# A graph-attention layer: VectorE unpacks the adjacency bits straight from PSUM, with three places for signs

## The edit

Both halves of a supertile are transposed into one PSUM bank, side by side, and VectorE's `unpack` reads that bank as int32 through a strided view; ScalarE's `copy_bits` and the buffer `bits` are gone. The first `turn` of a supertile waits until the `unpack` of the one before has read the bank. The signs get a third place. One `turn` moves from ahead of the first granule into it.

```diff
--- before.py
+++ after.py
@@ -54,6 +54,7 @@
     GR = 2 * NC
     NG = NB * GR
     LEAD = 3
+    SB = 3
     NA = 3
     BYTES = 0x78787878
 
@@ -81,12 +82,9 @@
         ring = sb("ring", [P, SLOTS * PT * JC], i32)
         slots = ring[:, :].rearrange("p (s t j) -> p s t j", s=SLOTS, t=PT)
         gen_adj = ring[:, 0:N]
-        signs = sb("signs", [P, 2 * PT * JC], fp8)
-        signs_p = signs[:, :].rearrange("p (b t j) -> p b t j", b=2, t=PT)
+        signs = sb("signs", [P, SB * PT * JC], fp8)
+        signs_p = signs[:, :].rearrange("p (b t j) -> p b t j", b=SB, t=PT)
         packs = sb("packs", [P, 2 * 512], u16)
-        bits = sb("bits", [P, 2 * JT * 64], u16)
-        bits16 = bits[:, :].rearrange("p (n t r m) -> p n t r m", n=2, t=JT, r=16)
-        bits32 = bits[:, :].bitcast(i32).rearrange("p (n w) -> p n w", n=2)
         nibbles = sb("nibbles", [P, 2 * JT * 32], i32)
         nibble = nibbles[:, :].rearrange("p (h t w) -> p h t w", h=2, t=JT)
         below = sb("below", [P, (JT + NA) * 256])
@@ -168,7 +166,7 @@
         acc = [[bank[2], bank[3]], [bank[4], bank[5]]]
         pk = bank[6]
         tr = bank[7][:, :].bitcast(fp16)
-        tr_u = bank[7][:, :].bitcast(u16)
+        tr_bits = bank[7][:, :].bitcast(i32).rearrange("p (q t r) -> p t r q", q=2, t=JT)
         wT_b, sdT_b, mean_b, rows_b = bank[3], bank[4], bank[3], [bank[2], bank[5]]
 
 
@@ -178,7 +176,6 @@
         packed = sem("packed")
         pack_copied = sem("pack_copied")
         turned = sem("turned")
-        bits_in = sem("bits_in")
         nibbles_done = sem("nibbles_done")
         below_act, below_dve = sem("below_act"), sem("below_dve")
         neg_ready, pos_ready = sem("neg_ready"), sem("pos_ready")
@@ -400,9 +397,9 @@
 
                 piece = b * NC * SLOTS + c * SLOTS + s
                 act.wait_ge(adj_in[s], b * NC * 16 + c * 16 + 16)
-                wait(act, packed, piece - 1)
+                wait(act, packed, piece - (SB - 1))
                 act.sem_inc(act_waits, 1)
-                nc.scalar.activation(signs_p[:, s % 2], slots[:, s], ACT.Sign, bias=minus_half,
+                nc.scalar.activation(signs_p[:, piece % SB], slots[:, s], ACT.Sign, bias=minus_half,
                                      saturate=False).then_inc(signed, 1)
 
             def copy_pack(half, q):
@@ -411,13 +408,6 @@
                 wait(act, turned, half - 1)
                 nc.scalar.activation(packs[:, bass.ts(q, 512)], pk[:, :], ACT.Identity,
                                      bias=half_top).then_inc(pack_copied, 1)
-
-            def copy_bits(half, n, q):
-                act.wait_ge(turned, half + 1)
-                wait(act, nibbles_done, (half - q) - 2 if isinstance(half, int) else half - (q + 2))
-                nc.scalar.activation(bits16[:, n, :, :, 2 * q:2 * q + 2],
-                                     tr_u[:, 0:512].rearrange("p (t r m) -> p t r m", t=JT, r=16),
-                                     ACT.Copy).then_inc(bits_in, 1)
 
             for g in range(XG):
                 tiles = bass.ts(g, XT)
@@ -453,7 +443,6 @@
                 .then_inc(exps, 1)
             nc.scalar.activation(row_f[:, :, 1], stat[:, 5, :], ACT.Exp, scale=ALPHA - 1)\
                 .then_inc(exps, 1)
-            copy_bits(0, 0, 0)
             fast = is_fast(act)
             with act.If(fast == 1):
                 def halves_hi(g):
@@ -510,7 +499,7 @@
                         halves_hi(c + 1)
                     packing = b * GR + (i + LEAD)
                     signing = b * GR + (i + LEAD + 1)
-                    pc, pq = (i + LEAD) // 2, (i + LEAD) % 2
+                    pq = (i + LEAD) % 2
                     sgc, sgq = (i + LEAD + 1) // 2, (i + LEAD + 1) % 2
                     if within(signing):
                         sign(b, sgc, 2 * sgq)
@@ -520,19 +509,15 @@
                         copy_sums(b, i - (GR - 2))
                     if within(signing):
                         sign(b, sgc, 2 * sgq + 1)
-                    if within(packing):
-                        copy_bits(packing, pc % 2, pq)
 
                 sign(0, 0, 3)
                 halves_hi(0)
                 copy_pack(1, 1)
                 compare(0, 0, 0, by_act(0))
                 sign(0, 1, 0)
-                copy_bits(1, 0, 1)
                 sign(0, 1, 1)
                 copy_pack(2, 0)
                 sign(0, 1, 2)
-                copy_bits(2, 1, 0)
                 sign(0, 1, 3)
                 for b in range(NB):
                     for i in range(GR):
@@ -703,11 +688,11 @@
                 def unpack(b, c):
 
                     n = b * NC + c
-                    v.wait_ge(bits_in, n * 2 + 2)
+                    v.wait_ge(turned, n * 2 + 2)
                     wait(v, pos_ready, n * 8)
                     for h, (shift, by) in enumerate(((ALU.logical_shift_left, 3),
                                                      (ALU.logical_shift_right, 1))):
-                        nc.vector.tensor_scalar(nibbles[:, bass.ts(h, JT * 32)], bits32[:, c % 2, :],
+                        nc.vector.tensor_scalar(nibble[:, h].rearrange("p t (r q) -> p t r q", q=2), tr_bits,
                                                 by, BYTES, shift, ALU.bitwise_and)\
                             .then_inc(nibbles_done, 1)
 
@@ -915,15 +900,16 @@
                     for s in range(4):
                         last = nc.tensor.matmul(pk[32 * s:32 * s + 32, :],
                                                 weights[:, t].rearrange("p r m -> p (r m)"),
-                                                signs_p[:, part, u, bass.ts(s, 512)],
+                                                signs_p[:, (half * 2 + part) % SB, u, bass.ts(s, 512)],
                                                 start=(t == 0), stop=(t == 3), tile_position=(0, 32 * s))
                 last.then_inc(packed, 1)
 
             def turn(half, q):
                 pe.wait_ge(pack_copied, half + 1)
-                wait(pe, bits_in, half)
+                if q == 0:
+                    wait(pe, nibbles_done, half)
                 for u in range(4):
-                    last = nc.tensor.transpose(tr[:, bass.ts(u, P)],
+                    last = nc.tensor.transpose(tr[:, q * 512 + u * P:q * 512 + (u + 1) * P],
                                                packs[:, q * 512 + u * P:q * 512 + (u + 1) * P].bitcast(fp16),
                                                ident16[:, :])
                 last.then_inc(turned, 1)
@@ -1027,7 +1013,7 @@
                         pe.wait_ge(acc_copied, b * 6 + 3 * h - 3)
                     sums(b, c, h, 1)
 
-                    if within(packing - 1) and not (first and i == 0):
+                    if within(packing - 1):
                         turn(packing - 1, 1 - pq)
                     if c == 0 and not first:
                         pe.wait_ge(round_read, b * 2 + (h - 1))
@@ -1067,7 +1053,7 @@
                     last.then_inc(round_pe, 1)
                     join(pk, 1, range(HT)).then_inc(round_pe, 1)
                     sums(b, c, 1, 0, range(JT // 2, JT)).then_inc(last_pos, 1)
-                    pe.wait_ge(bits_in, NG)
+                    pe.wait_ge(nibbles_done, NG)
                     for u in range(2):
                         pe.wait_ge(acc_copied, b * 6 + 6 + u)
                         last = join(bank[7], 0, range(2 * u, 2 * u + 2))
@@ -1085,7 +1071,6 @@
                 mean(1)
                 for part in range(2):
                     pack(2, 0, part)
-                turn(2, 0)
                 pe.wait_ge(den_w_ready, 2)
                 pe.wait_ge(den_zero, 2)
                 pe.wait_ge(merge_ready, 1)
```

## The program it belongs to

```python
h = jnp.maximum(_layernorm(x, axis=-1), 0.0)
Wh = h @ W
e = (Wh @ a_src)[:, None] + (Wh @ a_dst)[None, :]
e = jnp.where(e > 0, e, 0.2 * e)
scores = jnp.where(adj > 0, e, -9e15)
out = x + jax.nn.elu(jax.nn.softmax(scores, axis=1) @ Wh)
```

## Where the time went without the edit

| | |
|---|---|
| measured time (median of 3, lowest to highest) | 770.02 us (769.82 to 770.67) |
| profiled execution, its own time; span | 768.41 us; 766.7 us |
| TensorE busy | 707.1 us, 92% |
| VectorE busy | 701.3 us, 91% |
| ScalarE busy | 693.3 us, 90% |
| DMA | 279.46 MB, 364 GB/s over the span |

### Profiler output for the unedited kernel

The page is one execution under the profiler, slowest core; times in us unless marked ns, Lnnn a source line. Parts: engine busy times, 40 slices in busy tenths (PEclk is TensorE's granted clock), DMA queues, the critical chain, the costliest instruction groups (busy, mean ns, idle before and its releaser), DMA issues. The chain is left out here.

```text
span 766.7 us, 14443 instructions
## 1 busy us (share of the span) xinstructions
PE 707.1 (92%) x5828; PEld 337.1 (44%) x5828; DVE 701.3 (91%) x1219; ACT 693.3 (90%) x453; POOL 46.0 (6%) x54
## 2 busy tenths in 40 slices
PE   2668988999999999999999999999999999999996
PEld 2533333454445444554445444554445444554433
DVE  4899999799998999899998999899998999899982
ACT  3999989899999999999999999999999999999812
POOL 2200000000000003000020003000000003000100
PEclk9987999999999999999999999999999999999998
DMA  9989998999999999999999999999999999999100
GB/s 248 420 333 397 394 384 327 395 343 390 378 409 421 397 406 400 406 408 391 396 411 421 385 409 405 408 408 392 400 409 420 383 406 406 409 406 393 50 1 16
DMA packets 46868, 279.46 MB, mean 364 GB/s; under 512 B 12048, under 2 KB 12176, under 8 KB 14032
## 3 DMA queue, kind: packets, MB, share of 16 engines
q1 hardware_dynamic: 44448, 270.84, 88.7%
q0 software_dynamic: 2208, 7.60, 2.7%
q10 hardware_dynamic: 144, 0.07, 0.0%
HBM read 276.33 MB, written 2.16 MB: 363 GB/s over the span
## 5 line engine op out<-in xcount | busy, mean ns | idle before, releaser
L405 ACT ACTIVATE signs<-ring,sc 128x4096 fp8e4<-128x4096 int32 x128 | 474.3, 3705 | 17.1 <-issue 17.0
L991 PE MATMUL bank<-masks,feat 128*128 128x512 fp8e4 x2048 | 468.0, 382 | 21.7 <-DVE masks L724 18.1
L991 PEld LDWEIGHTS bank<-masks,feat 128*128 128x128 f16 x2048 | 193.9, 98 | 266.8 <-issue 57.5
L697 DVE TENSOR_SCALAR below<-rows,neg_d 128x1024 uint8<-128x1024 f32 x416 | 280.0, 750 | 3.4
L724 DVE SCALAR_TENSOR_TENSOR masks<-nibbles,below 128x512 int32<-128x512 int32 x256 | 159.5, 684 | 8.1 <-ACT below L471 7.7
L730 DVE SCALAR_TENSOR_TENSOR masks<-nibbles,masks 128x512 int32<-128x512 int32 x256 | 159.2, 682 | 0.0
L1002 PE MATMUL bank<-masks,den_w 128*2 128x512 fp8e4 x2048 | 121.6, 379 | 0.0
L471 ACT ACTIVATE below<-rows,sd 128x1024 int8<-128x1024 f32 x96 | 106.6, 1147 | 0.2 <-DMA rows<-sd_rows 0.2
L1002 PEld LDWEIGHTS bank<-masks,den_w 128*2 128x2 f16 x2048 | 47.8, 84 | 61.9 <-issue 1.0
L916 PE MATMUL bank<-signs,weigh 128*32 128x512 fp8e4 x1024 | 68.2, 385 | 6.7 <-ACT signs L405 3.8
L418 ACT ACTIVATE bits<-bank 128x512 uint16<-128x512 uint16 x64 | 37.7, 589 | 9.3 <-PE bank L926 9.3
(11 more groups left out here) (126 smaller groups left out, 218.7 us busy)
## 6 DMA issues: line engine op xcount, KB each, us to landing
ring<-in_adj SPq DMA_DIRECT2D x128, 2048.0 KB, 11.2
rows<-sd_rows POOLq DMA_DIRECT2D x7, 512.0 KB, 11.3
feat<-in_x SPq DMA_DIRECT2D x4, 512.0 KB, 5.5
big<-in_x POOLq DMA_DIRECT2D x8, 256.0 KB, 11.8
out_x<-big POOLq DMA_DIRECT2D x7, 256.0 KB, 8.1
out_x<-big SPq DMA_DIRECT2D x2, 128.0 KB, 2.7
sd_rows<-sdT ACTq DMA_DIRECT2D x1, 64.0 KB, 7.3
w<-in_L_gnn_W SPq DMA_DIRECT2D x2, 16.0 KB, 3.1
```

The lines of the kernel that those rows point to most:

```text
L405: nc.scalar.activation(signs_p[:, s % 2], slots[:, s], ACT.Sign, bias=minus_half, saturate=False).then_inc(signed, 1)
L697: ins = nc.vector.tensor_scalar(below8[:, below0(c) + t, :], s_rows[:, n], neg_d[:, j:j + 1], 120.0, ALU.is_le, ALU.mult)
L991: ins = nc.tensor.matmul(acc[k][h][:, :], feats[:, k, tile_of(c, t), :], masks8[:, h, k, t, :], start=(c == 0 and t == 0), stop=(c == NC - ...
```

## On the chip

Faster: a run takes 1.3% less time than it did.

| | before | after |
|---|---|---|
| measured time, median (lowest to highest) | 770.11 us (769.82 to 770.67) | 760.5 us (758.9 to 761.47) |
| ratio | | 0.9872, 95% interval 0.9853 to 0.9891 |
| span of the profiled execution | 766.7 us | 757.2 us |
| end of block 0 to end of block 6 (last write of `num`) | 202.7 to 719.3 us | 203.7 to 709.3 us |

A forecast was written before the change was run, and what follows sets the result against it. TensorE's own work was to keep a block at 87 us, VectorE needing 86.4; from nearly 89 us, each block falls some 1 to 1.5 us, in about seven blocks 7 to 10 us, giving 763 us, range 755 to 770.

The forecast's parts named there:

- the copies that leave ScalarE: ScalarE: 37.7 us of copies go, with 9.3 us of waiting for a transpose, leaving several us to spare per block.
- 20.7 us of waiting for bits: VectorE ahead of the unpacking: its wait for ScalarE, 20.7 us in all, 2.21 us in one supertile, goes.
- waits behind ScalarE's comparisons: VectorE: these waits should shrink as well, beyond the net gain of about 4 us; no size given.
- the waits of the signs: ScalarE held by TensorE's packing, signs having two places: one sign stood 0.97 us; the third place should take these waits.
- The unpacking's price: VectorE's unpacking: two reads from PSUM estimated at 1.3 us against 0.76 from SBUF, some 17 us more work.
- the 1.1 us for each read that was feared: VectorE's strided PSUM reads: 1.4 us more per supertile, VectorE the bound, about 778 us; slower by over 0.2%: chance 0.15.
- The floor by TensorE: Mid-run blocks: TensorE's own work, busy 87.08 of 89 us, keeps a block at 87 us.
- VectorE's need: VectorE in one block: 84.2 + 2.2 = 86.4 us needed with the dearer reads.
- The transfers: DMA: must follow at about 407 GB/s; expected to, without much to spare, having reached 421 early on.

## Looking back

### Why the prediction was right, and where its reasons were wrong

**The main cause of the gain is the third place for signs.** With that alone, and the bits still copied by ScalarE, the kernel took 755.1 us against 769.6: 14.5 us less (ratio 0.9826, 95% interval 0.9809 to 0.9842). With everything but the third place it took 772.6 us: 3 us more than before. Added to that, the third place is worth 12.1 us, down to the 760.5 us of the whole change. So the change is a gain of 14.5 us, of which the other part, unpacking from PSUM, gives some 4 to 5 us back: 5.4 us by the medians (755.1 and 760.5), 3.5 by the ratios to before (0.9826 and 0.9872, whose intervals just do not meet).

**Time and range: right.** 763 us in a range of 755 to 770 was forecast, 760.5 us measured; a block was to get 1 to 1.5 us shorter and got 1.8 shorter. That the time came out so near is luck in part: the part of the change that was to bring the gain costs 4 to 5 us, and the third place, which had no term of its own in the sum, brings 14.5. What kept the forecast near is its floor, TensorE's own work in a block, which the blocks reached for another reason.

**Where the gain comes from: wrong.** The prediction put it on the copies that leave ScalarE: VectorE would lose 20.7 us of waiting for bits and pay 17 us, a net gain of about 4 us, with waits behind ScalarE's comparisons shrinking as well; the third place only took away the waits of the signs. The step that failed is to take VectorE's wait for bits as the cost of the copy. It was the cost of a late ScalarE. ScalarE works in a fixed order, sign, copy of the packs, sign, copy of the bits, comparison. With two places the first sign of a granule (half of a supertile) cannot start until TensorE has packed half of the present granule: it began 0.74 us after the packing's start. So everything behind it is late, and it is what stands last in that order that VectorE waits for: with the copies in place the bits (16.4 us between 165 and 698 us) and the comparison (6.4 us), with the copies gone and two places the comparison (10.4 us). In both TensorE then waited 12.4 us for masks, and a block took 86.1 us. Without the copies, 28.9 us in that stretch, ScalarE waited ahead of signs for 37.8 us where 14.5 had been, so most of what it saved went there. With three places the sign looked at began 0.15 us ahead of the packing. With the copies still there, VectorE's waits for ScalarE fell from 22.8 to 9.9 us, and TensorE's wait for masks is 0.6 us with the copies and 1.8 without them; a block takes 84.0 and 84.3 us.

**The unpacking's price: right in size, wrong in its weight.** An estimate of 1.3 us for two reads of PSUM and 17 us in all was made from another PSUM operation of 691 ns; 1.28 us and 16.8 us were measured; the 1.1 us for each read that was feared did not come. The Trainium skill, in "VectorE: DVE Perf Modes", section "Why PSUM operands drop a tier", says that any PSUM operand holds an fp32 operation to the 1x rate, since the mode 2x_2P needs both SBUF read ports. The words here are int32, of which the section does not speak, but the trace fits: 680 ns from PSUM against 420 ns from SBUF for the same 512 elements. The reads from PSUM also go through a strided view, and no run has the one without the other, so how the 260 ns are shared between the two is not shown.

Where this lands differs by stage. From 46 to 143 us VectorE has hardly a gap (19.79 of 20 us busy from 60 to 80), and the first four supertiles took 96.3 us from comparison to comparison with the whole change, 94.4 with the third place alone: the dearer reads, nearly whole (4 x 0.53 = 2.1 us). The starts of the first and the fifth comparison, the whole change first:

```profile
46.45 8.71 DVE L682 TENSOR_SCALAR below<-rows,neg_d 128x1024 uint8<-128x1024 f32 x13
...
142.75 8.70 DVE L682 TENSOR_SCALAR below<-rows,neg_d 128x1024 uint8<-128x1024 f32 x13
...
45.48 8.70 DVE L698 TENSOR_SCALAR below<-rows,neg_d 128x1024 uint8<-128x1024 f32 x13
...
139.92 8.70 DVE L698 TENSOR_SCALAR below<-rows,neg_d 128x1024 uint8<-128x1024 f32 x13
```

In the six blocks behind, most of it is hidden beside TensorE: 505.6 us against 504.2. Another 1.0 us of the difference between these two kernels lies ahead of the first comparison (46.45 against 45.48 us), where nothing is unpacked yet; its cause is open.

With one of the two unpacking instructions left out, which brings VectorE's unpacking to 21.8 us, close to the 24.1 us from SBUF, the kernel took 752.3 us. Against the 755.1 us of the third place alone, which has about the same unpacking work and the copies still on ScalarE, taking the copies away is then worth at most about 3 us; against the whole change the dearer reads cost at most about 8 (6.9 by the ratios, 0.9872 and 0.9783). The run saves 2.3 us more VectorE work than an equal price would, so both figures are rough.

**The floor by TensorE: right, on a wrong scale.** The prediction took a stretch of 89 us for a block and said that TensorE keeps it at 87. A block was 86.1 us by the ends of blocks, and TensorE's work in it 87.08/89 of that, 84.2 us. That is where the block stopped: 84.3 us, with TensorE busy for 88.71 of 89 us, and 84.0 us with the third place alone, busy for all 89. The floor is not hard: with one unpacking instruction left out a block took 83.6 us (ends at 200.4 and 702.1 us), TensorE again busy for all 89. VectorE's need was on the same wrong scale: 84.17/89 of 86.1 is 81.4 us, not 84.2, so with the dearer reads it lay below TensorE's all the same.

**The transfers: right.** They had to follow at about 407 GB/s and followed at 410, with a DMA share of 1.01 in which no engine waited for them in the middle. That share did not say that they were the bound: with half of the unpacking and half of TensorE's weighing of the denominators left out the kernel still came down to 748.3 us, with 418 GB/s in the same 89 us, and only there did ScalarE wait for loads, 12.9 us.

### What to carry to other kernels

When an engine with a fixed order waits for a buffer that another engine frees late, everything behind it in that order is late, and in this trace it was booked as waits for what stood last in line; look at what the engine stood on first, and give that buffer another place before moving work off the engine. A change that mends two things at once should be split: here one part was worth 14.5 us and the other cost 4 to 5. Here, where three engines were each over 94% busy, the work moved to VectorE was nearly invisible (1.4 us in six blocks), and it landed almost in full where VectorE alone was at its limit, in the first block (1.9 of 2.1 us).

### What the runs showed that was not expected

- The wait for a free place shows as "issue". Of the kernel before, signs began 0.75 us after the start of the packing row in the timeline at 413.07 (packing from 412.32) and 0.74 us at 400.95 (from 400.21), with 0.97 and 0.42 us idle "issue" ahead of them. The row of the packing holds two pieces, and the sign waits for the first of them. Only the steady distance gives it away, and with the third place these waits were gone.
- A DMA share of 1.00 to 1.01 went with 402, 406, 410, 413, 415 and 418 GB/s in the same stretch of the six kernels: the share was full before the rate was.
- Taking 46 us of busy time from TensorE, which was busy for all of 89 us, brought 4 us: VectorE, busy for 87.67 of 89 us then, and the transfers stood right behind it.
